# Attention phase of a two-layer transformer kernel: the look-ahead of the softmax maxima goes from eight units to six, and POOL takes two small jobs from VectorE

## The chip, the cores and the metric

One core of a Trainium2 chip runs the whole kernel. The metric is the device time of one execution in microseconds (us).

## The reference, cut to what matters

The kernel computes two transformer layers on 8 batches of 512 tokens with 128 features. The change touches only the attention of the first layer, 16 heads of 8 features:

```python
energy = jnp.einsum('nqhd,nkhd->nhqk', Q, K) / jnp.sqrt(jnp.float32(HEAD_DIM))
attn = jax.nn.softmax(energy, axis=-1)
out = jnp.einsum('nhqk,nkhd->nqhd', attn, V).reshape(N, S, EMBED)
return _lora_linear(out, Wo, bo, Ao, Bo)
...
x = x + _L0_attn_ref(xn, ...) + _L0_ffn_ref(xn, ...)
```

The `_L0_ffn_ref` of this sum is a mixture of 8 experts, one for each token: tokens are scattered into blocks by expert, and a later phase runs the experts on the blocks.

## The kernel before, in words

The kernel has four phases, one after the other: a token phase (normalisation, projections), the attention phase (`attention_phase`, line 712), the expert phase (line 530) and the second layer. The attention phase is about half of the span.

**Tiling.** A batch has 16 units (`UNITS`). Unit u = 4r + t treats head group r (four heads, `QUAD`) and query or key tile t of 128. For each of the four heads j of a unit, TensorE (PE) makes two score tiles. The first, `maximum` (line 792), has 128 queries on the partitions and 512 keys along the free axis; VectorE (DVE) reduces it to the row maximum, negated (line 970). It goes through a ring of three PSUM banks (`TURNS` = 3), so PE can be three tiles ahead of DVE. The second, `scores` (line 811), has keys on the partitions and queries along the free axis, and the maxima of the whole head group are already part of its operand Q2, so that ScalarE (ACT) can take the exponential at once (line 943). It has its own ring of three banks. `results` (line 819) multiplies the probabilities of the unit before with V, in two halves of eight small matmuls, at i = 2 and i = 3 of a unit.

**The look-ahead.** The maxima must be in Q2 before the scores of their group. So PE and DVE work on the maxima of a unit `AHEAD` = 8 units ahead of the scores: a prologue makes the maxima of units 0 to 7, each unit of the body makes those of unit u + 8, and the last eight units of the last batch have none to make.

**From maxima to Q2.** When the four units of a group are reduced, DVE splits the maxima into two bf16 parts (`split_maxima`, lines 977 and 979), PE turns them (`turn_maxima`, line 801, transpose at line 808), DVE copies the turned rows out of PSUM (`copy_maxima`, line 986), and SyncE (SP) issues two small DMAs into Q2 (`place_maxima`, line 765). `MAXIMA_TURNED` = (0, 6, 8, 12) names the unit of each group in which that happens; PE turns at i = 2, DVE copies after its fourth reduction of the unit. SP also issues the 19 DMAs that load the stacked operands of the next batch (`stack`), between the placements of group 1 and group 2. PE waits for the placement at the first unit of a group (`m_placed`).

**From results to the output.** ACT copies the unnormalised results of a group out of PSUM after the first unit of the next group (`copy_group`, line 933). PE turns them with four transposes, one behind each pair of score tiles (`turn_group`, line 841), in the units `GROUP_TURNED` = (2, 7, 10, 14), and DVE scales them (`scale_group`, lines 991 and 993). In unit 3 PE turns the finished batch (`turn_batch`), in unit 4 it applies the output projection (`project`, line 865), and in unit 5 DVE adds the result to X (`add_output`, line 1000). The turned maxima, turned groups, turned batch and projection all share one PSUM bank (`MB`), which is why there are waits among them.

**POOL.** GpSimd (POOL) computes the slot of each token (`place_tokens`, line 484) as soon as DVE has counted the blocks (`count_blocks`, in the prologue), then issues 32 indirect DMAs that scatter the tokens (line 758), and has nothing else to do in this phase.

The order of the work is written out by hand: each engine runs its own unrolled loop over units in program order, and semaphores tie them together. The last lines of each engine's part (after `batches(...)`) drain the last batch. An engine never passes an instruction that waits.

Of the kernel before, what the change touches and what calls it, by code (L numbers as in the profile page):

```python
# [10 lines left out]
ALU = mybir.AluOpType  # L11
ACT = mybir.ActivationFunctionType
AX = mybir.AxisListType
ds = bass.ds

P = 128
NB, S, D = 8, 512, 128
TOK = NB * S
TPB = S // P
# [692 lines left out]
def attention_phase(nc, ctx, A, g):  # L712
# [10 lines left out]
    RL = sb("c_RL", [P, TPB, QUAD])  # L723
    OT = sb("c_OT", [P, TPB, GRP, QUAD, HD])
    OF = sb("c_OF", [P, S])
    UNITS = GRP * TPB
    AHEAD = 2 * TPB
    SCB, OB, MB = 3, 6, 7
    HEAD = (2, 3, 0, 1)

    TURNS = 3
    MAXIMA_TURNED = (0, 6, 8, 12)
    GROUP_TURNED = (2, 7, 10, 14)
    M_DMAS = 2

    mx_made, mx_read, mx_high, mx_split, m_turned, m_copied, m_placed = (sem("c_" + n) for n in (
# [1 line left out]
    scattered = sem("c_scattered")  # L738
    s_made, exp_done, pv_done, o_copied, o_turned, inverted, o_scaled = (sem("c_" + n) for n in (
        's_made', 'exp_done', 'pv_done', 'o_copied', 'o_turned', 'inverted', 'o_scaled'))  # L740
    f_turned, f_copied, y_made, y_added = (sem("c_" + n) for n in ('f_turned', 'f_copied', 'y_made', 'y_added'))

    def batches(eng, body):

# [7 lines left out]
    with nc.Block() as block:  # L752
        @block.gpsimd
        def _(pool):
            place_tokens(nc, pool, g)
            pool.wait_ge(g['cleared'], 16)
            for t in range(NT):
                pool.indirect_dma_start(out=XS[:, :], out_offset=bass.IndirectOffsetOnAxis(ap=SLOT[:, t:t + 1], axis=0),  # L758
                                        in_=XNORM[:, t, :], in_offset=None,
                                        bounds_check=SLOTS - 1, oob_is_err=True).then_inc(scattered, 16)  # L760
            pool.wait_ge(scattered, 16 * NT)

        @block.sync
# [27 lines left out]
        def _(pe):  # L791
# [9 lines left out]
            def turn_maxima(n, r):  # L801

                pe.wait_ge(mx_split, GRP * n + r + 1)

                wait(pe, o_scaled, GRP * n + r - 2)
                if r == 2:
                    wait(pe, y_added, n)
                nc.tensor.transpose(PS[0:2 * QUAD * TPB, MB, 0:P // 2].bitcast(BF16), MHL[:, r % 2, :, :, :].rearrange(
                    "p c j t -> p (c j t)"), identb[:, :]).then_inc(m_turned, 1)

# [30 lines left out]
            def turn_group(n, r, t, maxima=True):  # L841

                if t == 0:
                    pe.wait_ge(o_copied, GRP * n + r + 1)
                    if maxima:
                        pe.wait_ge(m_copied, GRP * n + r + 3)
                    else:
                        pe.wait_ge(o_scaled, GRP * n + r)
                tr = nc.tensor.transpose(PS[:, MB, t * P:(t + 1) * P], OS[:, t * P:(t + 1) * P], ident[:, :])  # L849
                if t == TPB - 1:  # L850
                    tr.then_inc(o_turned, 1)

            def turn_batch(n, t):

                if t == 0:
                    pe.wait_ge(o_scaled, GRP * (n + 1))
                tr = nc.tensor.transpose(PS[:, MB, t * P:(t + 1) * P],
                                         OT[:, t, :, :, :].rearrange("p r j d -> p (r j d)"), ident[:, :])
                if t == TPB - 1:
                    tr.then_inc(f_turned, 1)  # L860
# [9 lines left out]
            def body(n, par, q, first, last):  # L870
                for u in range(UNITS):
                    r, t = u // TPB, u % TPB
                    more = not (last and u + AHEAD >= UNITS)
                    mx = ahead(n, par, u)
                    if t == 0:
                        pe.wait_ge(m_placed, 16 * M_DMAS * (GRP * n + r + 1))
                    if u + AHEAD == UNITS and more:
                        pe.wait_ge(stacked[1 - par], 16 * STACK_DMAS * (q + 1 + par))
                    for i in range(QUAD):
                        if more:  # L880
                            maximum(*mx, i)
                        scores(n, par, u, i)
                        if u == GROUP_TURNED[r] and r > 0:
                            turn_group(n, r - 1, i, maxima=not (last and r == GRP - 1))
                        if u == GROUP_TURNED[0] and not first:
                            turn_group(n - 1, GRP - 1, i)
                        if u == 3 and not first:
                            turn_batch(n - 1, i)
                        if u == 4 and i >= 2 and not first:
                            project(n - 1, 2 * i - 4)  # L890
                            project(n - 1, 2 * i - 3)
                        if u == MAXIMA_TURNED[r] and i == 2 and not (last and r == GRP - 1):
                            turn_maxima(n if r < GRP - 1 else n + 1, (r + 1) % GRP)
                        if i >= 2:
                            earlier_results(n, par, u, first, i - 2)
# [30 lines left out]
        def _(act):  # L926
            def copy_batch(n):
                act.wait_ge(f_turned, n + 1)
                nc.scalar.copy(OF[:, :], PS[:, MB, :]).then_inc(f_copied, 1)

            def copy_group(n, r):
                act.wait_ge(pv_done, UNITS * n + TPB * (r + 1))
                nc.scalar.copy(OS[:, :], PS[:, OB, :]).then_inc(o_copied, 1)

            def body(n, par, q, first, last):
                for u in range(UNITS):
                    r, t = u // TPB, u % TPB
                    for j in range(QUAD):
                        k = QUAD * (UNITS * n + u) + j
                        act.wait_ge(s_made, k + 1)  # L940
                        if j == 0:
                            wait(act, pv_done, UNITS * n + u - 1)
                        nc.scalar.activation(PR[:, u % 2, HEAD[j], :], PS[:, SCB + k % TURNS, :], ACT.Exp,  # L943
                                             scale=float(HD) ** -0.5).then_inc(exp_done, 1)
                    if t == 0 and r > 0:
# [14 lines left out]
            batches(act, body)  # L960
            copy_group(NB - 1, GRP - 1)
            copy_batch(NB - 1)

        @block.vector
        def _(dve):
            def maximum(n, par, u, j):
# [2 lines left out]
                dve.wait_ge(mx_made, k + 1)  # L969
                nc.vector.tensor_reduce(MX[:, r % 2, j, t:t + 1], PS[:, k % TURNS, :], AX.X, ALU.max,  # L970
                                        negate=True).then_inc(mx_read, 1)

            def split_maxima(n, r):

                dve.wait_ge(mx_read, QUAD * (UNITS * n + TPB * (r + 1)))
                wait(dve, m_turned, GRP * n + r - 1)
                nc.vector.tensor_copy(MHL[:, r % 2, 0, :, :], MX[:, r % 2, :, :]).then_inc(mx_high, 1)
                dve.wait_ge(mx_high, GRP * n + r + 1)
                nc.vector.tensor_tensor(MHL[:, r % 2, 1, :, :], MX[:, r % 2, :, :], MHL[:, r % 2, 0, :, :],
                                        ALU.subtract).then_inc(mx_split, 1)  # L980

            def copy_maxima(n, r):
                dve.wait_ge(m_turned, GRP * n + r + 1)
# [10 lines left out]
                                        RL[:, :, :].unsqueeze(3).to_broadcast([P, TPB, QUAD, HD]),  # L994
                                        ALU.mult).then_inc(o_scaled, 1)

            def add_output(n):
                dve.wait_ge(y_made, n + 1)
                x = X[:, ds(n * TPB, TPB), :]
                nc.vector.tensor_tensor(x, PS[:, MB, :].rearrange("p (t d) -> p t d", d=D), x, ALU.add).then_inc(y_added, 1)  # L1000

            def body(n, par, q, first, last):
                for u in range(UNITS):
                    r, t = u // TPB, u % TPB
                    more = not (last and u + AHEAD >= UNITS)
                    mx = ahead(n, par, u)
                    if more:
                        maximum(*mx, 0)
                    if u == 5 and not first:
                        add_output(n - 1)  # L1010
                    if u == 5 and first:
                        name_blocks(nc, dve, g)
                    if more:
                        maximum(*mx, 1)
                        maximum(*mx, 2)
                        maximum(*mx, 3)
                    if u == MAXIMA_TURNED[r] and not (last and r == GRP - 1):
                        copy_maxima(n if r < GRP - 1 else n + 1, (r + 1) % GRP)
                    if u == GROUP_TURNED[r] and r > 0:
                        scale_group(n, r - 1)  # L1020
                    if u == GROUP_TURNED[0] and not first:
                        scale_group(n - 1, GRP - 1)
                    if more:
                        if t == TPB - 1:
                            split_maxima(mx[0], mx[2] // TPB)

            choose_experts(nc, dve, g)
            for u in range(AHEAD):
                for j in range(QUAD):
                    maximum(0, 0, u, j)  # L1030
                if u == TPB:
                    copy_maxima(0, 0)
                    count_blocks(nc, dve, g)
                if u % TPB == TPB - 1:
                    split_maxima(0, u // TPB)
            batches(dve, body)
            scale_group(NB - 1, GRP - 1)
            add_output(NB - 1)
def second_layer_phase(nc, ctx, A, g, out):


# [613 lines left out]
```

## Time and profile before

| what | value |
|---|---|
| median of 3 runs | 813.76 us (811.84 to 814.8) |
| the profiled execution, its own time | 814.14 us |
| its span, first to last instruction | 812.4 us |
| PE busy | 706.0 us, 87% |
| DVE busy | 637.4 us, 78% |
| ACT busy | 487.1 us, 60% |
| POOL busy | 156.3 us, 19% |
| mean granted TensorE clock | 0.927 |

The time of the profiled execution is its span and 1.7 us around it. A busy share is an average over four phases with different limits. In the profile's line of engine shares in 40 slices, the attention phase is slices 3 to 22; there PE and DVE both stand at 9 tenths and ACT at 7 or 8. PE's busy time is modelled and its matmuls overlap, so 9 tenths there does not mean that it has no time left.

### The profile page before, as it was taken

How to read it: one execution, taken by the hardware profiler on the slowest of the kernel's cores; microseconds unless marked ns; L12 is line 12 of the kernel's file. 1: busy time of each engine (PE TensorE's matmuls, PEld its weight loads, DVE VectorE, ACT ScalarE, POOL GpSimd, SP SyncE). 2: the span in 40 equal slices, each digit the busy share in tenths (PEclk: the TensorE clock that was granted, in tenths of full speed). 3: DMA queues.
4: the chain of work that ended last, by engine and by line, in shares of the span. 5: the costliest groups of instructions: out<-in, count | busy, mean ns of one | idle time of the engine just before them, and what ended most of it. 6: DMA issues, size and time to landing. Idle time of an engine off the chain costs nothing. (4 is left out here: it accounts for less than half of the span.)

```text
span 812.4 us, 15017 instructions
## 1 busy us (share of the span) xinstructions
PE 706.0 (87%) x5473; PEld 395.3 (49%) x5473; DVE 637.4 (78%) x1340; ACT 487.1 (60%) x965; POOL 156.3 (19%) x191
## 2 busy tenths in 40 slices
PE   5969899999999999999998899954887797797795
PEld 3621223232332333332232899942675675675684
DVE  7779998999999899999970366415688888889864
ACT  4704787888878787878887344422354544554461
POOL 5707720000000000000000000036325425424100
PEclk9976999999999999999999999986698988998996
DMA  4662311111110111111000122210000000000000
GB/s 147 196 185 68 100 57 50 32 54 32 56 31 12 45 31 54 32 55 31 2 18 15 48 64 63 64 34 13 13 1 27 14 14 27 13 14 27 1 14 26
DMA packets 39545, 36.19 MB, mean 45 GB/s; under 512 B 5672, under 2 KB 35112, under 8 KB 39472
## 3 DMA queue, kind: packets, MB, share of 16 engines
q1 hardware_dynamic: 30816, 22.43, 9.1%
q10 hardware_dynamic: 6608, 8.61, 3.7%
q0 software_dynamic: 2048, 4.20, 1.7%
q8 instruction: 44, 0.72, 0.4%
q14 instruction: 29, 0.24, 0.1%
HBM read 19.09 MB, written 13.50 MB: 40 GB/s over the span
## 5 line engine op out<-in xcount | busy, mean ns | idle before, releaser
L970 DVE TENSOR_REDUCE c_MX<-PS 128x1 f32<-128x512 f32 x512 | 320.1, 679 | 25.8 <-PE PS L798 24.4
L943 ACT ACTIVATE PR<-PS 128x512 f32<-128x512 f32 x512 | 283.8, 601 | 81.9 <-PE PS L816 78.9
L798 PE MATMUL PS<-K,ARENA 48*128 48x512 bf16 x512 | 187.0, 400 | 18.9 <-DVE c_MX L970 13.1
L816 PE MATMUL PS<-ARENA,K 64*128 64x512 bf16 x512 | 180.1, 389 | 0.0
L829 PE MATMUL PS<-PR,VB 128*32 128x256 f32 x2048 | 164.7, 393 | 1.2 <-ACT PR L943 0.5
L798 PEld LDWEIGHTS PS<-K,ARENA 48*128 48x128 bf16 x512 | 44.7, 94 | 164.0 <-DVE c_MX L970 128.5
L1144 POOL DMA_INDIRECT WALL<-results_sorted,d_slots x32 | 37.0, 1155 | 440.0 <-DVE d_slots L1444 431.5
L829 PEld LDWEIGHTS PS<-PR,VB 128*32 128x32 f32 x2048 | 41.3, 108 | 48.9 <-issue 31.5
L589 PE MATMUL PS<-b_XBT,ARENA 128*128 128x128 f32 x468 | 60.3, 280 | 0.0
L589 PEld LDWEIGHTS PS<-b_XBT,ARENA 128*128 128x128 f32 x468 | 56.8, 196 | 0.1
L657 DVE TENSOR_TENSOR b_HT<-PS,b_SG 128x384 f32<-128x384 f32 x39 | 21.7, 558 | 37.4 <-PE PS L589 34.5
L816 PEld LDWEIGHTS PS<-ARENA,K 64*128 64x128 bf16 x512 | 44.1, 93 | 12.1 <-ACT PR L943 6.3
L849 PE MATMUL PS<-ident,c_OS 128*128 128x128 f32 x128 | 41.1, 325 | 4.0 <-DVE c_MT L986 3.3
L1363 ACT COPY WALL<-PS 128x256 f32<-128x256 f32 x32 | 11.9, 372 | 47.1 <-PE PS L1246 47.1
L1246 PE MATMUL PS<-ident,ARENA 128*128 128x128 f32 (+1 forms) x96 | 19.1, 316 | 20.7 <-DVE ARENA L175 20.7
L849 PEld LDWEIGHTS PS<-ident,c_OS 128*128 128x128 f32 x128 | 17.6, 138 | 32.8 <-issue 31.6
L758 POOL DMA_INDIRECT tokens_sorted<-XNORM,SLOT x32 | 31.4, 980 | 10.4 <-issue 9.4
L599 PE MATMUL PS<-WALL,b_HT 128*128 (+1 forms) x234 | 32.6, 275 | 0.1
L1261 PE MATMUL PS<-WF,WALL 128*128 128x128 f32 (+1 forms) x192 | 30.7, 302 | 0.8 <-ACT WALL L1364 0.8
L635 ACT COPY b_YB<-PS 128x128 f32<-128x128 f32 x39 | 10.4, 266 | 33.1 <-PE PS L599 33.1
L1276 PE MATMUL PS<-TURNS,SW 128*128 128x512 f32 x32 | 27.4, 1010 | 2.8 <-ACT TURNS L1378 2.8
L599 PEld LDWEIGHTS PS<-WALL,b_HT 128*128 128x128 f32 (+1 forms) x234 | 29.2, 192 | 0.3 <-issue 0.3
(224 smaller groups left out, 1091.5 us busy)
## 6 DMA issues: line engine op xcount, KB each, us to landing
WALL<-in_experts ACTq DMA_DIRECT2D x8, 576.0 KB, 3.7
qk_parts<-TURNS SPq DMA_DIRECT2D x8, 512.0 KB, 3.4
ARENA<-qk_parts SPq DMA_DIRECT2D x96, 32.0 KB
K<-qk_parts SPq DMA_DIRECT2D x48, 64.0 KB
tokens_sorted<-zeros ACTq DMA_DIRECT2D x1, 2496.0 KB, 11.5
b_XB<-tokens_sorted SPq DMA_DIRECT2D x39, 64.0 KB, 1.9
results_sorted<-b_YB SPq DMA_DIRECT2D x39, 64.0 KB, 1.5
VB<-V SPq DMA_DIRECT2D x8, 288.0 KB
```

The source lines that it names most:

```text
L589: mm = nc.tensor.matmul(PS[:, bank + b % 2, c * P:(c + 1) * P], WGU[:, b % 2, k + c * P:k + (c + 1) * P], XBT[:, b % 2, :], start=True, st ...
L599: mm = nc.tensor.matmul(PS[:, YBK + b % 2, 0:D], HT[0:w, b % 2, c * P:(c + 1) * P], WALL[0:w, ds(experts[b], 1), k:k + P].rearrange("p a h ...
L758: pool.indirect_dma_start(out=XS[:, :], out_offset=bass.IndirectOffsetOnAxis(ap=SLOT[:, t:t + 1], axis=0), in_=XNORM[:, t, :], in_offset=None,
L798: nc.tensor.matmul(PS[:, k % TURNS, :], Q2[strip, par, r, j % PAIR, t * P:(t + 1) * P], K2[strip, par, r, :], start=True, stop=True).then_ ...
L816: nc.tensor.matmul(PS[:, SCB + k % TURNS, :], K2[strip, par, r, t * P:(t + 1) * P], Q2[strip, par, r, HEAD[i] % PAIR, :], start=True, stop ...
L829: mm = nc.tensor.matmul(PS[32 * j:32 * j + 32, OB, q], VB[:, par, k:k + 32], PR[:, u % 2, j, q], start=(t == 0 and half == 0), stop=(t == ...
L849: tr = nc.tensor.transpose(PS[:, MB, t * P:(t + 1) * P], OS[:, t * P:(t + 1) * P], ident[:, :])
L943: nc.scalar.activation(PR[:, u % 2, HEAD[j], :], PS[:, SCB + k % TURNS, :], ACT.Exp, scale=float(HD) ** -0.5).then_inc(exp_done, 1)
L970: nc.vector.tensor_reduce(MX[:, r % 2, j, t:t + 1], PS[:, k % TURNS, :], AX.X, ALU.max, negate=True).then_inc(mx_read, 1)
L1144: pool.indirect_dma_start(out=YG[:, t, :], out_offset=None, in_=YS[:, :], in_offset=bass.IndirectOffsetOnAxis(ap=slots[:, t:t + 1], axis=0 ...
L1261: mm = nc.tensor.matmul(y, HT[0:w, t % 2, c * P:(c + 1) * P], WF[0:w, (2 * IC + c) * P:(2 * IC + c + 1) * P], start=False, stop=(c == IC - 1))
L1276: nc.tensor.matmul(PS[:, 2 + k, :], WT[4 + k], XT[:, 0, :], start=True, stop=True).then_inc(projected, 1)
```

## The change

The maxima are made six units ahead. The turns move to units 2, 6, 10, 14 for the maxima (at i = 1 and no longer i = 2; DVE copies them before its fourth reduction of the unit and no longer after it) and 1, 7, 11, 15 for the groups. POOL splits the maxima. The projected batch is copied out of PSUM by ACT into a new tile OY, and POOL adds it to X. POOL splits groups 0 and 1 before it places the tokens, and the 32 scatters are dealt out, six before each of the next splits. The waits that guard the shared PSUM bank are adapted.

```diff
-    AHEAD = 2 * TPB
+    AHEAD = TPB + TPB // 2
-    MAXIMA_TURNED = (0, 6, 8, 12)
-    GROUP_TURNED = (2, 7, 10, 14)
+    MAXIMA_TURNED = (2, 6, 10, 14)
+    GROUP_TURNED = (1, 7, 11, 15)
...
         @block.gpsimd
         def _(pool):
-            place_tokens(nc, pool, g)
-            pool.wait_ge(g['cleared'], 16)
-            for t in range(NT):
+            def split_maxima(k):
+                n, r = k // GRP, k % GRP
+                pool.wait_ge(mx_read, QUAD * (UNITS * n + TPB * (r + 1)))
+                wait(pool, m_turned, k - 1)
+                nc.gpsimd.tensor_copy(MHL[:, r % 2, 0, :, :], MX[:, r % 2, :, :]).then_inc(mx_high, 1)
+                pool.wait_ge(mx_high, k + 1)
+                nc.gpsimd.tensor_tensor(MHL[:, r % 2, 1, :, :], MX[:, r % 2, :, :], MHL[:, r % 2, 0, :, :],
+                                        ALU.subtract).then_inc(mx_split, 1)
+            def scatter(t):
                 pool.indirect_dma_start(...)
+            def add_output(n):
+                pool.wait_ge(y_copied, n + 1)
+                x = X[:, n * TPB:(n + 1) * TPB, :]
+                nc.gpsimd.tensor_tensor(x, OY[:, :].rearrange("p (t d) -> p t d", d=D), x, ALU.add).then_inc(y_added, 1)
+            AT_ONCE = 6
+            split_maxima(0)
+            split_maxima(1)
+            place_tokens(nc, pool, g)
+            pool.wait_ge(g['cleared'], 16)
+            for k in range(2, GRP * NB):
+                for t in range(min(NT, AT_ONCE * (k - 2)), min(NT, AT_ONCE * (k - 1))):
+                    scatter(t)
+                split_maxima(k)
+                if k % GRP == 2 and k > GRP:
+                    add_output(k // GRP - 1)
+            add_output(NB - 1)
+            pool.wait_ge(y_added, NB)
             pool.wait_ge(scattered, 16 * NT)
...
@@ PE, turn_maxima
-                wait(pe, o_scaled, GRP * n + r - 2)
+                wait(pe, o_scaled, GRP * n + r - (1 if r == 1 else 2))
                 if r == 2:
-                    wait(pe, y_added, n)
+                    wait(pe, y_copied, n)
@@ PE, turn_group
                     if maxima:
-                        pe.wait_ge(m_copied, GRP * n + r + 3)
-                    else:
+                        pe.wait_ge(m_copied, GRP * n + r + (2 if r == GRP - 1 else 3))
+                    if not maxima or r == GRP - 1:
                         pe.wait_ge(o_scaled, GRP * n + r)
@@ PE, turn_batch
                     pe.wait_ge(o_scaled, GRP * (n + 1))
+                    if n < NB - 1:
+                        pe.wait_ge(m_copied, GRP * (n + 1) + 2)
@@ PE, body
-                        if u == MAXIMA_TURNED[r] and i == 2 and not (last and r == GRP - 1):
+                        if u == MAXIMA_TURNED[r] and i == 1 and not (last and r == GRP - 1):
@@ ACT
+            def copy_output(n):
+                act.wait_ge(y_made, n + 1)
+                wait(act, y_added, n)
+                nc.scalar.copy(OY[:, :], PS[:, MB, :]).then_inc(y_copied, 1)
...
+                        if u == 5 and j == 1 and not first:
+                            copy_output(n - 1)
...
             copy_batch(NB - 1)
+            copy_output(NB - 1)
@@ DVE: split_maxima and add_output are gone, with their calls in the prologue, the body and the end
                     if more:
                         maximum(*mx, 1)
                         maximum(*mx, 2)
-                        maximum(*mx, 3)
                     if u == MAXIMA_TURNED[r] and not (last and r == GRP - 1):
                         copy_maxima(n if r < GRP - 1 else n + 1, (r + 1) % GRP)
+                    if more:
+                        maximum(*mx, 3)
```

## Rows read from the trace of the kernel before

**Rows 1.** Busy time of each engine (us, instructions), clock, DMA, in a steady stretch.
```profile
140.00:190.00 50.00, 48.06 (x453) 15.58 (x445) 46.62 (x94) 40.31 (x75) 0.00 (x0) 1.00 0.12 36
```
**Rows 2.** The reductions' and exponentials' lines: count, ns min/median/max, first and last start.
```profile
L970 DVE TENSOR_REDUCE c_MX<-PS x512: 668/679/693, 44.9 to 421.1; 128x1 f32<-128x512 f32 x171
L943 ACT ACTIVATE PR<-PS x512: 591/597/632, 68.8 to 441.8; 128x512 f32<-128x512 f32 x171
```
**Rows 3.** Timeline of DVE: start us, duration us, what, [idle before, releaser].
```profile
205.97 0.69 DVE L970 TENSOR_REDUCE c_MX<-PS 128x1 f32<-128x512 f32 x1 [0.27 <-PE PS L798]
...
207.12 2.48 DVE L970 TENSOR_REDUCE c_MX<-PS 128x1 f32<-128x512 f32 x4
209.64 0.17 DVE L977 CAST c_MHL<-c_MX 128x16 bf16<-128x16 f32 x1
...
209.94 2.48 DVE L970 TENSOR_REDUCE c_MX<-PS 128x1 f32<-128x512 f32 x4
212.34 0.20 DVE L986 COPY c_MT<-PS 32x128 bf16<-32x128 bf16 x1
...
237.34 4.26 DVE L970 TENSOR_REDUCE c_MX<-PS 128x1 f32<-128x512 f32 x7
241.87 0.69 DVE L970 TENSOR_REDUCE c_MX<-PS 128x1 f32<-128x512 f32 x1 [0.27 <-PE PS L798]
...
256.86 1.28 DVE L970 TENSOR_REDUCE c_MX<-PS 128x1 f32<-128x512 f32 x2
```
**Rows 4.** Timeline of PE, in a group-turning unit and around a turn of maxima.
```profile
203.82 0.39 PE L798 MATMUL PS<-K,ARENA 48*128 48x512 bf16 x1
...
204.40 0.39 PE L798 MATMUL PS<-K,ARENA 48*128 48x512 bf16 x1
...
205.55 0.39 PE L798 MATMUL PS<-K,ARENA 48*128 48x512 bf16 x1
...
209.66 0.39 PE L798 MATMUL PS<-K,ARENA 48*128 48x512 bf16 x1
...
210.08 0.23 PE L808 MATMUL PS<-identb,c_MHL 128*32 128x128 bf16 x1
...
210.68 0.39 PE L798 MATMUL PS<-K,ARENA 48*128 48x512 bf16 x1
...
211.58 0.39 PE L798 MATMUL PS<-K,ARENA 48*128 48x512 bf16 x1
```
**Rows 5.** Timeline of POOL: first steps of the token placement, scatters 1 and 6.
```profile
62.06 0.19 POOL L496 COPY r_ends<-r_nblk 128x8 f32<-128x8 f32 x1 [24.61 <-DVE r_nblk L481]
62.32 0.19 POOL L499 COPY r_ends<-r_ends 128x1 f32<-128x1 f32 x1
...
68.45 1.26 POOL L758 DMA_INDIRECT tokens_sorted<-XNORM,SLOT  x1 [0.91 <-POOL SLOT L509]
...
75.13 0.97 POOL L758 DMA_INDIRECT tokens_sorted<-XNORM,SLOT  x1 [0.30 <-issue]
```
**Rows 6.** Timeline of all engines: copy of a group on ACT, placement DMAs on SP.
```profile
211.71 0.58 ACT L933 COPY c_OS<-PS 128x512 f32<-128x512 f32 x1
...
230.96 7.57 SPq L770 DMA_DIRECT2D ARENA<-c_MT  x4
```
**Rows 7.** TensorE before the phase starts, and the granted clock in two stretches.
```profile
43.66 0.60 PE L798 MATMUL PS<-K,ARENA 48*128 48x512 bf16 x3 [3.33 <-DMA VB<-V]
...
44.00:48.00 4.00, 2.58 (x7) 0.40 (x4) 3.93 (x9) 0.00 (x0) 0.00 (x0) 0.67 1.02 296
...
74.00:76.00 2.00, 2.00 (x16) 0.49 (x14) 0.91 (x2) 0.78 (x2) 1.70 (x2) 0.50 0.45 145
```
**Rows 8.** Timeline: start of batch 1 on DVE, the last addition, a POOL addition of this size.
```profile
116.12 1.28 DVE L970 TENSOR_REDUCE c_MX<-PS 128x1 f32<-128x512 f32 x2
...
448.15 0.69 DVE L1000 TENSOR_TENSOR X<-PS,X 128x512 f32<-128x512 f32 x1 [2.58 <-PE PS L865]
...
549.15 1.26 POOL L1155 TENSOR_TENSOR X<-X,WALL 128x512 f32<-128x512 f32 x1
```

More of the change, by code:

```diff
@@ L725, in attention_phase @@
     OF = sb("c_OF", [P, S])
+    OY = sb("c_OY", [P, S])
     UNITS = GRP * TPB
-    AHEAD = 2 * TPB
+    AHEAD = TPB + TPB // 2
     SCB, OB, MB = 3, 6, 7
@@ L740, in attention_phase @@
         's_made', 'exp_done', 'pv_done', 'o_copied', 'o_turned', 'inverted', 'o_scaled'))
-    f_turned, f_copied, y_made, y_added = (sem("c_" + n) for n in ('f_turned', 'f_copied', 'y_made', 'y_added'))
+    f_turned, f_copied, y_made, y_copied, y_added = (sem("c_" + n) for n in ('f_turned', 'f_copied', 'y_made', 'y_copied', 'y_added'))
     def batches(eng, body):
@@ L971, in maximum @@
                                         negate=True).then_inc(mx_read, 1)
[L973 to L980, printed above, removed]
             def copy_maxima(n, r):
@@ L995, in scale_group @@
                                         ALU.mult).then_inc(o_scaled, 1)
[L997 to L1000, printed above, removed]
             def body(n, par, q, first, last):
@@ L1008, in body @@
                         maximum(*mx, 0)
-                    if u == 5 and not first:
-                        add_output(n - 1)
                     if u == 5 and first:
@@ L1022, in body @@
                         scale_group(n - 1, GRP - 1)
-                    if more:
-                        if t == TPB - 1:
-                            split_maxima(mx[0], mx[2] // TPB)
             choose_experts(nc, dve, g)
@@ L1033, in _ @@
                     count_blocks(nc, dve, g)
-                if u % TPB == TPB - 1:
-                    split_maxima(0, u // TPB)
             batches(dve, body)
             scale_group(NB - 1, GRP - 1)
-            add_output(NB - 1)
 def second_layer_phase(nc, ctx, A, g, out):
```

## The prediction

> **What bounds the kernel now.** I read the engine shares, then the windows of the attention phase, then the timelines of DVE and PE over one batch. In a steady 50 us [rows 1] DVE is busy 46.6 and PE 48.1, ACT 40.3, POOL not at all, and the clock is full. Neither DVE nor PE has much room, so the question is which of them ends last in each unit, and the timelines answer it. Below, D(u,j) is the start of DVE's j-th reduction in body unit u and P(u,j) that of PE's j-th pair of score tiles (one for maxima, one for scores).
>
> DVE starts a reduction every 0.60 us (four end 2.48 after the first starts, and the next instruction follows at 2.40) [rows 3]: 2.40 for a unit. A split adds 0.43 to a unit (cast 0.73 after the last reduction starts, next reduction at 1.03), a copy of maxima 0.13, the scaling of a group 0.55 (205.97 to 207.12, less 0.60). PE can run a pair 0.22 after another; a pair with eight result matmuls takes 0.90, with one transpose 0.58, with both 1.15 [rows 4]. A plain unit is 2.22 on PE and so bound by DVE; a unit that turns a group is about 3.5, and there PE is the slower one: DVE sits idle 0.27 before its last reduction of unit 10, at 241.87 [rows 3]. A batch takes 46.92 (209.94 to 256.86) [rows 3]. So the bound alternates, with the three-bank ring between.
>
> Four hand-over times make the schedule below: P to D is 0.42 (205.55 to 205.97) [rows 3, 4]; D to the pair three tiles later 0.74 (208.92, the fourth start of 207.12, to 209.66); DVE to POOL 0.06 after its end; a POOL step of this size 0.27 until the next may start, some 0.21 to its end [rows 5]. Checked on the group of units 9 to 12 before: reductions from 237.34, seven without a gap, the eighth at 4.53 after the first. My steps give 4.52.
>
> **The change, part by part.**
>
> *Work taken from DVE.* Four splits (4 x 0.43) and one addition (0.69 as an instruction, some 0.6 in the stream [rows 8]) leave each batch: 2.3 us. In return ACT gets one copy of 0.58 per batch [rows 6] and POOL 4 x 0.5 and 1.26 [rows 8]. ACT has 10 us in 50 idle [rows 1] and POOL all of them: nothing, as long as nobody waits for them. SP's place for the placement of group 1 moves behind unit 2, and the 19 stack DMAs with it; they are wanted at unit 10 and no longer at 8, so still hidden. Before, the placement of group 2 was issued at 230.96 [rows 6] and PE began unit 8 with it before 234.4 (D(9,0) 237.34, less 2.52 for the unit and 0.42) [rows 3]: it lands in under 3.4 us. Now each placement has about that long. Nothing, but with little in hand.
>
> *The turn of the maxima.* Here the removed work comes back. PE must wait for the split, and the split is now on POOL and wanted one pair earlier. Before, the turn came 1.16 after the last reduction's start (208.92, turn 210.08) and stood behind the third pair, which had gone at 209.66, and the results that follow fill the gap [rows 4]. After: reduction 0.68, hand-over 0.06, two POOL steps 0.48, hand-over 0.05: the turn at D(u-1,3) + 1.27, the third pair at + 1.33. Before it was at + 0.74. PE is in-order, so scores and maxima both wait.
>
> Schedule of units 9 to 12 from D(9,0) = 0: D(9,3) 1.79, P(10,2) 3.12, which DVE still gets in time (3.54 against 3.59). But from there PE is the slower one: P(10,3) 4.01, P(11,0) 4.90, then unit 11 with its transposes, P(11,3) 7.21, D(11,3) 7.63, scaling, D(12,0) 8.78, D(13,0) 11.17. Before, the same group took 11.02, with its split. DVE loses 0.43 of work and gets 0.95 of idle time in place of 0.34. Units 5 to 8 follow the same steps, 11.17. Units 13 to 15 give 8.78, against 8.50 before (256.86 less 237.34 and 11.02).
>
> Units 0 to 4: the group turned in unit 1 waits for ACT's copy (ends 1.61 after P(0,3), [rows 6]), so D(1,1) comes 0.25 late and D(1,3) at 4.97. The turn in unit 2 is only 0.16 later than PE could be; units 3 (batch turned) and 4 (projection) are PE's as before; D(5,0) is 15.47. The first nine units are 26.6, against 27.4 before (209.94 to 237.34), where the addition and two splits stood. Sum of a batch: 15.47 + 11.17 + 11.17 + 8.78 = 46.6, against 46.92. **0.3 us a batch**, of 2.3 removed.
>
> *The look-ahead.* The phase has 128 + AHEAD unit slots. The prologue loses two (2 x 2.40) and two splits (0.7): the body starts 5.5 earlier. Two of the last eight units, which had no maxima, get them. PE has the maximum pairs for free (they run beside the scores), so this costs some 0.3 to 0.5 each.
>
> *The scatters.* POOL does the token placement only after the split of group 1, thus after body unit 1. Unit 1 ends at about 69.8 (body start 64.0, first units at half clock as before [rows 7]), split by 70.3. From the start of the placement to the end of the sixth scatter is 14.0 us (62.06 to 76.10) [rows 5], so the split of group 2 comes at 85.0. PE wants it in unit 6, about 82. One wait of about 3 us, in the first batch alone: later, six scatters (6 x 1.28) fit into a group of 11. D(6,2) is then 85.9, and batch 1 starts at 113.5 against 116.1 [rows 8].
>
> *The end.* In place of DVE's 0.69 [rows 8], ACT's 0.58 and POOL's 1.26 with two hand-overs: + 1.3.
>
> *Sum.* Batch 1 at 113.5 (- 2.6). Six batches at 46.6: 393.1, against 397.6 (116.12 + 6 x 46.92): - 4.5. The last batch: ten units with maxima, the turn in unit 10, then units 11 and 15 at 3.3 (2.22 and four transposes of 0.26 [rows 4]) and three at 2.22 bring the last exponential to 437.4, against 441.8 [rows 2]: - 4.4. With the end + 1.3: **- 3.1 us**. The later phases are untouched. The profiled execution took 814.14, so 811.0; it stands 0.4 above the median of 813.76, and I keep 811.0 for what I have not priced (a second wait instruction on POOL for each split).
>
> **Bounds of what the trace doesn't show.** The split on POOL at 16 columns: from below the step of 0.19 for 8 columns [rows 5], from above the far 1.26 for 512 columns [rows 8]. A straight line between them gives 0.21 for 16 columns; I take that, since the small row is nearest, and for the range double it, 0.2 us more a step. Each 0.1 us more costs four turns in 7.5 batches, 3 us. If PE needed no waiting at all for it, the group would take 10.58, a batch 1.9 less.
>
> Two rules speak against this. POOL's steps at 62 us took 0.19 each [rows 5] while DVE was reducing. The Trainium skill, Perfetto Trace Analysis, Optimizing Scalar/DVE Operations, says that GpSimd and DVE share a read port, so that moving work between them might not help. By the rule the split would come later or the reductions slower; by the row neither. The second: the granted clock is full all through the steady part [rows 1], though PE waits for DVE in nearly every unit. The Trainium skill, TensorE: Matmul & The Clock Gate, A second HAM failure mode: psum-queue depth-cycling, says that short idle times between groups of matmuls can make the clock swing. Here PE would get idle times of 0.7 four times a batch; by the rule rival 3 would repeat, by the row it does not.
>
> **The rivals.**
>
> 1. *DVE alone sets the pace* (faster). If PE has slack that my steps miss, the turn's wait costs nothing, and the 2.3 us taken from DVE come back nearly whole: 1.9 a batch more, 7 batches, 13 us: 798. For: PE's matmul ends are modelled, and its waits for DVE are many. Against: the seven gapless reductions and the 0.27 fit PE's steps to 0.01.
>
> 2. *POOL's split is late* (slower, the other side). Place: between the last reduction of units 1, 5, 9, 13 and the turn. With 0.35 us more for the two steps and their hand-overs, 4 x 7.5 x 0.35 = 10 us: 821. It decides from 0.25 more on (- 3 + 7.5: over the bound below). For: nothing in the trace shows POOL answering DVE 32 times in a row between scatters of 1 us. Against: 0.06 hand-over and 0.19 steps [rows 5].
>
> 3. *The clock falls at the one long wait* (slower by a little). PE idled 3.33 us before the phase, and the clock then stood at 0.67 over 44 to 48 [rows 7]. The wait in unit 6 is about as long. At half clock PE's 2.22 of a plain unit at most doubles, to 4.4 against the 2.9 a unit takes on average; two to three units: + 3 to 4 us, 814.5: no difference. Before, the clock was still at 0.50 in 74 to 76 [rows 7], so the rise takes that kind of time. Against: a dense stretch follows the wait at once.
>
> **How the numbers follow.** A measurement of this kernel can tell some 0.5%, 4.1 us, from no change: under 809.7 is faster, over 817.8 slower. The forecast, 811.0, with its own errors (0.1 us at a turn is 3 us) reaches from 806 to 816: chance 0.50, of which 0.20 fall under 809.7. Rival 1: 0.18, faster. Rival 2: 0.20, slower. Rival 3: 0.12, 0.10 of it no difference. Faster 0.38, within 0.5% 0.40, slower 0.22. The likeliest forecast has a range of 806 to 816 by itself; for 8 in 10 it must take in most of rivals 1 and 2: 799 to 820.
>
> **What would show it.** In the profile after: splits on POOL at steps of 0.27, the turn 1.3 after the last reduction's start, and PE waiting there for POOL some 0.6 to 1.0, 4 times a batch; DVE busy less, but idle more for PE; a batch of 46.6; first exponential at 63 to 64; one wait of 3 us in unit 6; last exponential at 437 to 438; end of the phase 1.3 later after it. The forecast is wrong if DVE's idle time per batch stays at 3 us (rival 1), if the POOL steps take 0.35 or more (rival 2), or if the clock shows 0.5 after 80 us (rival 3).

## The result and the profile after

The changed kernel takes 822.67 us (median), the kernel before in the same sessions 812.8. The ratio is 1.0111, with a 95% interval of 1.0066 to 1.0157: slower by some 9 us. The ratio leaves out one of the four executions, 857.03 us at a mean granted clock of 0.797, as being in the slow state. The profiled execution took 819.88, with a span of 818.2, 5.8 more than before, at a mean clock of 0.922. The other two took 822.47 and 822.88 at 0.918; no trace shows where they lost those 3 us, so the account below is one of 5.8 us and not of all 9.

The engine shares of the page after:

```profile
PE 705.0 (86%) x5473; PEld 395.5 (48%) x5473; DVE 627.9 (77%) x1268; ACT 488.6 (60%) x973; POOL 180.3 (22%) x263
```

DVE has lost 9.5 us of work (637.4 before) and the kernel got slower, so what left DVE was outweighed elsewhere. The first and last start of the exponentials, after:

```profile
L979 ACT ACTIVATE PR<-PS x512: 591/598/678, 63.5 to 443.5; 128x512 f32<-128x512 f32 x171
```

Against [rows 2]: the body starts 5.3 earlier (forecast 5.5), and its last exponential starts 1.7 later (forecast 4.4 earlier). Where it went, by three sets of rows. First DVE's timeline over one steady batch (start us, duration us, what, [idle before, releaser]):

```profile
197.60 0.25 DVE L1019 RECIPROCAL c_RL<-PS 128x16 f32<-128x16 f32 x1
...
198.15 6.76 DVE L1007 TENSOR_REDUCE c_MX<-PS 128x1 f32<-128x512 f32 x11
204.83 0.20 DVE L1014 COPY c_MT<-PS 32x128 bf16<-32x128 bf16 x1
205.11 0.69 DVE L1007 TENSOR_REDUCE c_MX<-PS 128x1 f32<-128x512 f32 x1
206.00 1.89 DVE L1007 TENSOR_REDUCE c_MX<-PS 128x1 f32<-128x512 f32 x3 [0.20 <-PE PS L825]
208.31 0.69 DVE L1007 TENSOR_REDUCE c_MX<-PS 128x1 f32<-128x512 f32 x1 [0.42 <-PE PS L825]
208.92 0.25 DVE L1019 RECIPROCAL c_RL<-PS 128x16 f32<-128x16 f32 x1
...
215.11 0.25 DVE L1019 RECIPROCAL c_RL<-PS 128x16 f32<-128x16 f32 x1
...
225.15 4.37 DVE L1007 TENSOR_REDUCE c_MX<-PS 128x1 f32<-128x512 f32 x7 [0.84 <-PE PS L825]
...
244.85 0.25 DVE L1019 RECIPROCAL c_RL<-PS 128x16 f32<-128x16 f32 x1
```

The scaling of unit 11 comes at 197.60 and again at 244.85: a batch takes **47.25 us**, against 46.92 before [rows 3] and 46.6 in the forecast. From one scaling to the next (197.60 to 208.92) a group takes 11.32, forecast 11.17. Of the 16 reductions between them, twelve run almost without a gap; of the last four, two wait for PE (0.20 and 0.42). Second, all engines around a turn of maxima, in the same group:

```profile
202.47 0.39 PE L825 MATMUL PS<-K,ARENA 48*128 48x512 bf16 x1
...
202.70 0.38 PE L825 MATMUL PS<-K,ARENA 48*128 48x512 bf16 x1
...
203.09 0.20 POOL L760 CAST c_MHL<-c_MX 128x16 bf16<-128x16 f32 x1 [10.83 <-DVE c_MX L1007]
203.36 0.22 POOL L762 TENSOR_TENSOR c_MHL<-c_MX,c_MHL 128x16 bf16<-128x16 f32 x1
203.63 0.23 PE L835 MATMUL PS<-identb,c_MHL 128*32 128x128 bf16 x1 [0.56 <-POOL c_MHL L762]
203.79 0.39 PE L825 MATMUL PS<-K,ARENA 48*128 48x512 bf16 x1
```

POOL's two steps are as forecast, 0.27 apart and 0.22 long, and PE turns 0.05 after them. PE had issued its second pair at 202.70 and waits there; the third goes at 203.79. So the wait is where the forecast had it, and the third pair a little later: the last reduction starts at 202.34 (198.15 and seven times 0.599, the pitch of [rows 3]), the third pair goes 1.45 after it, forecast 1.33; 0.10 of that is the turn itself (0.16 from the turn to the next pair, the forecast took 0.06). PE's idle time before the turn is 0.56 here; the forecast said 0.6 to 1.0, four times a batch, and it comes three times (21 times in the seven batches of the line under e3).

Third, batch 0: DVE, PE's turn, then the windows with the clock (PE, PEld, DVE, ACT and POOL busy with their instructions, clock, DMA share, GB/s).

```profile
80.31 3.07 DVE L1007 TENSOR_REDUCE c_MX<-PS 128x1 f32<-128x512 f32 x5
85.41 0.69 DVE L1007 TENSOR_REDUCE c_MX<-PS 128x1 f32<-128x512 f32 x1 [2.03 <-PE PS L825]
...
88.52 0.69 DVE L1007 TENSOR_REDUCE c_MX<-PS 128x1 f32<-128x512 f32 x1 [0.86 <-PE PS L825]
```
```profile
84.55 0.29 PE L835 MATMUL PS<-identb,c_MHL 128*32 128x128 bf16 x1 [2.52 <-POOL c_MHL L762]
```
```profile
80.00:84.00 4.00, 1.02 (x12) 0.19 (x4) 3.34 (x7) 1.67 (x3) 3.08 (x5) 0.80 0.51 169
84.00:88.00 4.00, 3.45 (x23) 0.82 (x23) 1.50 (x3) 1.19 (x2) 2.81 (x5) 0.50 0.15 51
88.00:92.00 4.00, 4.00 (x30) 1.32 (x30) 2.82 (x5) 2.38 (x4) 3.08 (x4) 0.85 0.17 57
```

In unit 6 PE stands idle 2.52 before its turn at 84.55 and DVE 2.03 behind it, forecast some 3, and the clock falls during the wait: 0.50 over 84 to 88. Units 6 and 7 then take 1.6 longer from there than in a steady batch. Last, the end of the phase. Timeline after:

```profile
450.41 1.26 POOL L773 TENSOR_TENSOR X<-c_OY,X 128x512 f32<-128x512 f32 x1 [21.89 <-ACT c_OY L963]
454.79 3.28 SPq L563 DMA_DIRECT2D b_XB<-tokens_sorted  x6
```

and the instructions of the phase's last line, after and before, of each engine's sequencer (ns, start):

```profile
L753 DVEq DRAIN  x1: 328/328/328, 446.9 to 446.9; - x1
...
L753 POOLq DRAIN  x1: 2677/2677/2677, 451.9 to 451.9; - x1
```
```profile
L752 POOLq DRAIN  x1: 2672/2672/2672, 111.3 to 111.3; - x1
...
L752 DVEq DRAIN  x1: 730/730/730, 448.2 to 448.2; - x1
```

From the last addition's end to the first load of the expert phase there are 3.1 us (451.67 to 454.79). Before, there were 0.3 (448.84 to 449.14). POOL closes this phase with a drain of 2.7 us. Before, it lay at 111, behind the last scatter and off the path; now POOL is the last engine to work, and all engines wait for it.

**The sum at marks of the two traces** (after less before; in brackets the forecast): group 0 scaled in unit 7 of batch 0, 91.77 against 93.20, - 1.4 (- 2.6); the same in batch 7, 422.54 against 421.70, + 0.8 (- 4.9); last exponential + 1.7 (- 4.4); last addition's end + 2.8 (- 3.1); first load of the expert phase + 5.65 (- 3.1). The later phases take the same time (363.4 us from the first load to the end of the span, 363.3 before).

### The profile page after: what moved, and what is told of

Read it like the earlier page. It is cut to its first block and busy times, and to the rows that moved or that the text cites. A ratio compares the mean times of both kernels' runs of the same rounds, so it can differ in the third digit from the quotient of the medians.

```text
span 818.2 us, 15048 instructions
## 1 busy us (share of the span) xinstructions
PE 705.0 (86%) x5473; PEld 395.5 (48%) x5473; DVE 627.9 (77%) x1268; ACT 488.6 (60%) x973; POOL 180.3 (22%) x263
## 5 line engine op out<-in xcount | busy, mean ns | idle before, releaser
L825 PE MATMUL PS<-K,ARENA 48*128 48x512 bf16 x512 | 182.4, 397 | 10.7 <-DVE c_MX L1007 4.5
L825 PEld LDWEIGHTS PS<-K,ARENA 48*128 48x128 bf16 x512 | 42.5, 93 | 141.8 <-DVE c_MX L1007 88.9
L760 POOL CAST c_MHL<-c_MX 128x16 bf16<-128x16 f32 x32 | 6.3, 197 | 318.1 <-DVE c_MX L1007 318.1
```

Of the source, the lines that this page charges most:

```text
L825: nc.tensor.matmul(PS[:, k % TURNS, :], Q2[strip, par, r, j % PAIR, t * P:(t + 1) * P], K2[strip, par, r, :], start=True, stop=True).then_ ...
```

## The experiments

My theory after the result had three costs: A, the wait of PE at the turn, which sets the steady batch; B, the wait for the scatters in batch 0 with a fall of the clock; C, POOL's drain at the end. Rivals: DVE's or POOL's own work sets the batch; the clock falls for other reasons; any engine pays such a gap. Each run has one profile, so what an edit took off a stretch is read from marks inside the phase; spans are compared with the 818.2 of the changed kernel.

**e1, the last addition on DVE.**

```diff
 POOL  -            add_output(NB - 1)
       -            pool.wait_ge(y_added, NB)
       +            pool.wait_ge(y_added, NB - 1)
 ACT   -            copy_output(NB - 1)
 DVE   +            dve.wait_ge(y_made, NB)
       +            dve.wait_ge(y_added, NB - 1)
       +            x = X[:, (NB - 1) * TPB:NB * TPB, :]
       +            nc.vector.tensor_tensor(x, PS[:, MB, :].rearrange(...), x, ALU.add).then_inc(y_added, 1)
```

> The changed kernel, but the last batch's result is added by DVE straight from PSUM, without ACT's copy and POOL's addition. Theory A (POOL's drain at the end of the phase, 2.7 us, stands on the path because POOL is the last engine to work there): the drain falls behind the last group of maxima, some 20 us before the end, and the first load of the expert phase comes at about 450.8 instead of 454.8: 4.0 us less in all, of which 2.7 is the drain and 1.3 the copy and the slower addition. Rival (every engine that ends last pays such a gap, or the gap comes from something that the barrier does now): only the 1.3 us come back, and 3 us stay between the last addition and the first load.

Timeline of e1, and its drain:

```profile
452.15 0.69 DVE L1055 TENSOR_TENSOR X<-PS,X 128x512 f32<-128x512 f32 x1 [3.50 <-PE PS L893]
453.13 2.79 SPq L563 DMA_DIRECT2D b_XB<-tokens_sorted  x5
```
```profile
L753 POOLq DRAIN  x1: 2748/2748/2748, 430.0 to 430.0; - x1
```

The gap is 0.3 again, with the drain, as long as ever, 20 us earlier. The rival is out. The other 0.9 of the 4.0 is missing here (from the last scaling to the first load 5.06, against 8.21): the projection ran at half clock in this execution, so that DVE waited 3.50 for it. In e6, below, where it did not, the same stretch is 4.15 (433.01 to 437.16), 4.06 less. The span, 816.7, is only 1.5 less and not 4.0, since batch 0 took longer in this execution (the scaling of unit 11 at 104.59, against 103.09), with the clock at 0.61, 0.50 and 0.61 over 84 to 96. The ratio to the kernel before is 1.0068 (1.0036 to 1.0099).

**e2, the scatters one group later.**

```diff
-  for t in range(min(NT, AT_ONCE * (k - 2)), min(NT, AT_ONCE * (k - 1))):
+  for t in range(min(NT, AT_ONCE * max(k - 3, 0)), min(NT, AT_ONCE * max(k - 2, 0))):
```

> The changed kernel, but the six scatters that stood before the split of group 2 stand after it, and all others one group later. Theory A (this one wait in unit 6 of batch 0 idles PE, and the clock falls through it): the wait of DVE (2.0 us) goes, the clock stays at 1.00 from 74 us on, and the 1.6 us that units 6 and 7 took longer go too: 3.7 us less; the steady period of 47.25 us stays. Rival (the clock falls for another reason, such as the half clock of the prologue): 2.0 us less, and the clock still shows 0.50 between 80 and 90.

```profile
80.00:84.00 4.00, 2.35 (x21) 0.79 (x25) 3.75 (x8) 1.92 (x5) 1.41 (x3) 1.00 0.32 108
84.00:88.00 4.00, 4.00 (x38) 1.36 (x32) 3.34 (x6) 2.89 (x5) 3.07 (x4) 1.00 0.20 59
```

The clock stays up, though PE still waits 0.93 for the split, and the scaling of unit 7 comes at 87.72 instead of 91.77, 4.05 earlier (0.3 of it by an earlier start). The steady batch stays at 47.25, and the span is 814.1, 4.1 less. The ratio to before is 1.0083 (1.0043 to 1.0123). Two of the five executions took 820.12 and 820.91 at a mean clock of 0.920 and 0.916, the other three 814.57 to 816.11 at 0.925. So the clock can still fall somewhere with this edit; where it fell in those two, no trace shows.

**e3, the turn behind the third pair.**

```diff
-  if u == MAXIMA_TURNED[r] and i == 1 and not (last and r == GRP - 1):
+  if u == MAXIMA_TURNED[r] and i == 2 and not (last and r == GRP - 1):
```

> The changed kernel, but PE turns the maxima behind the third pair of the unit (i = 2), as before the change. Theory A (the steady period is set by PE's wait for the split in front of the third pair, from which PE is the slower engine until the scaling): the fourth pair comes 1.83 after the start of the last reduction instead of 2.28, so 0.45 less in each of three groups and a little in unit 2, a batch of 45.8 instead of 47.25 us, 11 us less in all. Rival B (POOL's splits slow the reductions that run beside them, or DVE's own work sets the pace): the period stays within 0.3 of 47.25, and the total within 3 us.

DVE's timeline, the scalings of units 11 of two batches:

```profile
193.48 0.25 DVE L1019 RECIPROCAL c_RL<-PS 128x16 f32<-128x16 f32 x1
...
239.09 0.25 DVE L1019 RECIPROCAL c_RL<-PS 128x16 f32<-128x16 f32 x1
```

A batch of 45.61, a group of 10.86 (193.48 to 204.34). Span 806.9, 11.3 less, expected 11. PE's waits for the split over 100 to 430 us (total us, times, longest), before, in the changed kernel and in e3:

```profile
PE PS L808 <- DVE c_MHL L979: 0.2, 1, 0.2
...
PE PS L835 <- POOL c_MHL L762: 10.5, 21, 0.6
...
PE PS L835 <- POOL c_MHL L762: 2.6, 14, 0.5
```

One index, with the same work on every engine, is worth 11 us. The ratio to the kernel before is 0.9946 (0.9925 to 0.9967). A batch is now 1.3 shorter than before the change (46.92); how much of that is due to the work moved off DVE, no run shows, as none has the splits on DVE with the turn behind the third pair.

**e4, the look-ahead of eight units.**

```diff
-    AHEAD = TPB + TPB // 2
+    AHEAD = 2 * TPB
```

> The changed kernel, but with the look-ahead of eight units as before; turns, POOL's splits and the rest stay. The splits are then two units ahead of the turns. Theory A: PE never waits for a split; three groups of 10.65 instead of 11.31, a batch of 45.1 us, 16 us less over 7.5 batches; no wait for the scatters in batch 0 (3.7 less); a longer prologue (4 more): 15 to 16 us less in all, a time of about 806 to 807. Rival B (POOL's work beside DVE sets the period): a batch stays at 46.9 or more, and the time is 818 or more.

```profile
191.76 0.25 DVE L1019 RECIPROCAL c_RL<-PS 128x16 f32<-128x16 f32 x1
...
237.30 0.25 DVE L1019 RECIPROCAL c_RL<-PS 128x16 f32<-128x16 f32 x1
```

A batch of 45.54, a group of 10.69 (expected 45.1 and 10.65; the 0.4 in the rest of the batch stays unexplained): here no turn waits for a split, though POOL splits just as much beside DVE. Span 802.2, 16.0 less; the ratio is 0.9936 (0.9895 to 0.9977). e3 removes most of the wait and e4 all of it, in two different ways, and the batches agree within 0.1. Theory A holds.

**e7, the split back on DVE**, behind the group's last reduction (POOL's two instructions taken out, and POOL waits for DVE's split in their place; the same two put on DVE behind `maximum(*mx, 3)`).

> The changed kernel, but DVE splits the maxima, right behind the last reduction of the group; look-ahead, turns, scatters and POOL's additions stay. Theory A (PE sets the pace from the turn on, so the 0.43 us that a split costs DVE lie beside PE's work, and moving it to POOL bought nothing): the splits end 0.1 earlier in three groups, and in unit 2 the scaling is 0.4 later: a batch of 47.2 to 47.5 us, against 47.25. The wait for the scatters in batch 0 goes, since the split no longer stands behind them in POOL's queue (3.7 less): span 814 to 816. Rival B (DVE's work still sets the pace): 4 x 0.4 more a batch, 48.9 us, span 826 or more.

```profile
193.57 0.25 DVE L1017 RECIPROCAL c_RL<-PS 128x16 f32<-128x16 f32 x1
...
204.75 0.25 DVE L1017 RECIPROCAL c_RL<-PS 128x16 f32<-128x16 f32 x1
...
211.37 0.25 DVE L1017 RECIPROCAL c_RL<-PS 128x16 f32<-128x16 f32 x1
...
240.83 0.25 DVE L1017 RECIPROCAL c_RL<-PS 128x16 f32<-128x16 f32 x1
```
```profile
PE PS L825 <- DVE c_MHL L1005: 7.6, 21, 0.4
```

A batch of 47.26, against 47.25: with the turn behind the second pair, the 1.7 us of splits per batch that were taken from DVE bought nothing. Two small effects cancel in this. From the scaling of unit 15 to that of unit 1 (204.75 to 211.37, 6.62 against 6.19) the split does cost DVE its 0.43. In each of the other three stretches PE waits less, since the split ends earlier on DVE than on POOL, and the stretch is 0.14 shorter (a group of 11.18 against 11.32). Span 813.0 (the wait in batch 0 is gone), ratio to before 1.0047 (1.0032 to 1.0063). The rival, DVE's work sets the pace, would have had 48.9 and is out.

**e5, the three edits together (e1, e2 and e3).**

> The changed kernel with the three edits together: the last addition on DVE, the scatters one group later, the turn behind the third pair. Theory (three separate costs that add up): the period of 45.6 us of the third edit alone, no wait and no half clock in batch 0, first load of the expert phase 0.3 us after the last addition. From the span of the third edit alone, 806.9: 3.7 to 4.5 less for batch 0 and 4.0 less at the end, a span of 798.5 to 799.5, a time of about 801. If the half clock comes without the wait, 803 to 804.

Span 797.7, median 799.38, ratio to before **0.9842** (0.9821 to 0.9863): faster than both kernels, and a little better than expected. But a clock under 1.00 came back in batch 0, where PE waits only 0.33 for POOL:

```profile
80.00:84.00 4.00, 2.58 (x25) 0.64 (x17) 3.94 (x9) 2.27 (x4) 1.01 (x3) 0.83 0.35 121
84.00:88.00 4.00, 4.00 (x29) 1.09 (x29) 2.58 (x4) 2.36 (x4) 3.08 (x4) 0.75 0.19 59
```

**e6, eight units ahead and the last addition on DVE (e1 and e4).**

> The changed kernel with a look-ahead of eight units and the last addition on DVE. Theory: 4.0 us less than with eight units alone (span 802.2): 798.2, a time of about 800 to 801, the same as the other combination within 1 us, since the two units of prologue that six units save are paid back by the fourth of a microsecond that each turn costs. Rival (the drain is not hidden here): 802 or more.

```profile
436.17 0.69 DVE L1055 TENSOR_TENSOR X<-PS,X 128x512 f32<-128x512 f32 x1 [2.58 <-PE PS L893]
437.16 3.11 SPq L563 DMA_DIRECT2D b_XB<-tokens_sorted  x6
```

The first load in e4:

```profile
440.22 3.38 SPq L563 DMA_DIRECT2D b_XB<-tokens_sorted  x6
```

Ratio 0.9872 (0.9856 to 0.9887), span 800.0. That is 2.2 less than e4, not 4.0. At the end of the attention phase 3.06 are gained; there the last exponential was 1.0 later in this execution (429.9 against 428.9), and without that it is the 4.06 told above. The remaining 0.9 lies behind the phase, and its cause is open. The median, 801.94, is 2.6 above that of e5, where less than 1 was expected.

**e8 and e9, the clock in batch 0.** e8 is e5 with DVE's naming of the blocks in unit 9 of batch 0 and no longer in unit 5 (`if u == 9 and first`); e9 is e5, profiled again.

> The three edits together, and DVE names the blocks (line 516, 1.35 us of DVE) in unit 9 of batch 0 and no longer in unit 5. With the three edits the profile still showed the clock at 0.83 over 80 to 84 and 0.75 over 84 to 88, though POOL kept nobody waiting; PE was busy 2.58 of 4 us there, behind DVE's naming and the turn. Theory A (any pause of PE that follows so soon on the half clock of the prologue can bring it down, and the naming is the pause): the clock stays at 1.00 from 76 to 92, and batch 0 ends up to 1.5 us earlier. Rival (the fall is a matter of chance in this stretch, whatever the kernel does): a clock under 1.00 somewhere in 80 to 92, or the same times as with the three edits.

> The three edits together once more, unchanged, for a second look at the clock in batch 0. If the fall belongs to the kernel, the clock is under 1.00 between 80 and 88 again; if it is chance, it may stay at 1.00 as with the scatters' edit alone.

e8, then e9:

```profile
80.00:84.00 4.00, 3.67 (x34) 1.29 (x36) 3.83 (x8) 3.36 (x7) 2.65 (x4) 1.00 0.37 126
84.00:88.00 4.00, 4.00 (x47) 1.21 (x39) 3.54 (x8) 2.89 (x7) 3.08 (x4) 1.00 0.16 52
```
```profile
80.00:84.00 4.00, 3.17 (x28) 0.95 (x28) 3.83 (x9) 2.44 (x5) 1.67 (x3) 1.00 0.29 104
84.00:88.00 4.00, 4.00 (x40) 1.38 (x39) 3.54 (x8) 2.90 (x6) 2.95 (x4) 1.00 0.19 59
```

The clock stays up in both, so the same program has shown it both ways. The scaling of unit 1 of batch 1, in e5 and then in e9:

```profile
116.93 0.24 DVE L1017 RECIPROCAL c_RL<-PS 128x16 f32<-128x16 f32 x1
...
114.75 0.25 DVE L1017 RECIPROCAL c_RL<-PS 128x16 f32<-128x16 f32 x1
```

Of these 2.2 us, 0.6 come from the later start of e5 (first exponential 63.6 against 63.0), and the other 1.6 are what the clock cost. In e8 this scaling comes at 114.66, so beside e9 its edit bought 0.1. e8's median is 797.65, ratio 0.9822 (0.9789 to 0.9856), which its interval doesn't set apart from e5. What is shown: where PE waited 1.9 to 2.5 us for POOL, all three profiles (the changed kernel, e1, e3) had half clock during or after it; where it waited less than 1 us, one of five with six units ahead (e2, e5, e7, e8, e9) had. Whether e8's edit takes that chance away stays open.

## Why the prediction was wrong

Forecast 811.0, range 799 to 820, faster 0.38, the same 0.40, slower 0.22. Measured 822.67: outside the range, and on the side with the least chance. Two terms of the sum failed, the price of the turn of the maxima (2) and the end of the phase (5). The profiled execution, 819.88, would have stood just inside the range, but only because the range was wide: its attention phase ended 5.65 later, where 3.1 earlier was forecast.

1. *What bounds the kernel*: right. PE and DVE alternate, and the steps fit. The turn became the point from which PE is late, and e3, e4 and e7 confirm it. That 2.3 us less work for DVE would bring almost nothing was the forecast, and e7 shows it for the 1.7 us of splits.

2. *The turn of the maxima, and the sum of a batch*: the mechanism was right, the term too small. "The third pair at + 1.33" was 1.45. This counts three times a batch, and unit 2 (third pair 1.47 after the last reduction, forecast 1.33) with ACT's copy in unit 1 adds 0.22. So a batch took 47.25, not 46.6; by itself that turned a gain of 0.3 a batch into a loss of 0.3, 4.6 us over seven. When two schedules differ by 0.3 in 47, a step of 0.1 that four turns repeat decides the sign. The text priced such a step ("Each 0.1 us more costs four turns in 7.5 batches, 3 us.") and then kept a forecast with a gain. Its figure for a turn without any waiting, a group of 10.58, was near: e4 shows 10.69.

3. *The look-ahead*: right for the start (first exponential 63.5 against 68.8, forecast 63 to 64).

4. *The scatters*: wait at the place forecast, 2.5 on PE and 2.0 on DVE instead of 3 us. But the forecast of the likeliest case had the clock stay up; rival 3, with 0.12, was what came in this profile, for 1.6 us and not its 3 to 4. e2, without both, is 3.75 earlier at unit 7 beside its earlier start.

5. *The end*: here the prediction failed. "ACT's 0.58 and POOL's 1.26 with two hand-overs: + 1.3" was right for the last addition itself (+ 1.1), and left out what stands behind POOL's last instruction: a drain of 2.7. It is in the trace of before, as one instruction at 111.3, off the path. The term was added up from POOL's busy instructions alone, without those of its sequencer. e6 gives 4.06 back from the last scaling to the first load, and e1 3.15, with its projection at half clock.

Steps 2 and 5 together are most of the miss of the profiled execution: 8.75 at the first load is 4.6 from the batches, 2.8 from the drain, 1.2 from batch 0 and its clock, and the rest from the last batch.

Rival 1 (DVE alone sets the pace) was wrong. Rival 2 named the right place and the wrong cause: POOL's split was not late, its steps and hand-overs were those of [rows 5]. The excess came from PE's side of the turn; that rival 2's 821 lies near the measured time is chance. Of the two rules of the Trainium skill cited against the change, the shared port (Perfetto Trace Analysis, Optimizing Scalar/DVE Operations) is not seen at work: in the changed kernel the median of the 51 reductions that run beside one of POOL's splits is 678 ns and that of all others 681, against 679 before [rows 2]. Moving the splits did bring nothing, but by PE's wait, as e7 shows. Nor did the clock swing in the steady part, as TensorE: Matmul & The Clock Gate, A second HAM failure mode: psum-queue depth-cycling, in the Trainium skill tells of another kernel; it stood at 1.00 there though PE now waits for POOL some 0.5 us in three turns of each batch (21 times, 10.5 us over seven batches).

## What to carry to other kernels

When a step is moved to an idle engine, look at what its consumer does meanwhile: an in-order engine that waits for it stops everything behind it, and one pair of matmuls earlier or later was worth 11 us here (e3), while the splits that were moved were worth nothing as long as the turn stood early (e7). Before an engine becomes the last to work in a phase, read how long its sequencer takes to close it. Where the forecast gain per round is as small as the error of a step that recurs in the round, the sign is open, and the chances should say so.

## What the runs showed of the hardware

POOL's drain at the end of the attention phase took 2.67 to 2.75 us in every run, whether its last work was a scatter at 109 us, a split or an addition; ACT's took 0.6, DVE's 0.3 to 0.7, SP's 0.01, PE's 1.2, and 1.8 to 2.1 in e1, e3 and e5, the three in which its last matmuls ran at half clock. That is not a fixed price of POOL: in the traces before and after, its drain took 0.05 us at the end of the token phase, 0.03 to 0.04 at the end of the expert phase, in which it has no work, and 3.34 at the end of the second layer. What sets it, no run shows. In batch 0, where the clock has only just come up, it stood at 0.50 after PE's wait for the scatters in three of three profiles (it fell at 82.4 us, within the wait, in the changed kernel, and some 1 us after its end in e1 and e3), and in this stretch the same program showed 1.00 in one execution and 0.75 over four us in another. The phase's last matmuls also ran at 0.50 in some executions (e1, e3, e5) and at 1.00 in others, which is 0.6 to 0.9 us.
